# Large aggregation steps in another order with finer waits, `fc2` moved in the grapher, mixing unrolled with deeper rings

**Profiler page.** The page is one execution under the profiler, slowest core; times in us unless marked ns, Lnnn a source line. Parts: engine busy times, 40 slices in busy tenths (PEclk is TensorE's granted clock), DMA queues, the critical chain, the costliest instruction groups (busy, mean ns, idle before and its releaser), DMA issues. The chain is left out here.

```text
span 9376.8 us, 84057 instructions
## 1 busy us (share of the span) xinstructions
PE 6280.3 (67%) x26092; PEld 3162.9 (34%) x26286; DVE 5327.1 (57%) x5868; ACT 4362.6 (47%) x4790; POOL 3216.9 (34%) x1140
## 2 busy tenths in 40 slices
PE   7895666566666566676566623153998858988787
PEld 5671111111111111224211101142886546764453
DVE  2111888888888788442488666333222233575583
ACT  1223887788888788551488612101001211134445
POOL 0361888788888788000478302000000000000000
PEclk9997898889899888998888867566999978998898
DMA  7558111101210100456300212154657788943343
GB/s 124 140 188 226 19 19 27 54 27 18 36 18 19 63 27 10 134 152 114 94 1 10 65 55 44 32 96 129 103 90 134 164 168 149 233 120 126 117 119 130
DMA packets 1477062, 842.45 MB, mean 90 GB/s; under 512 B 638787, under 2 KB 1406041, under 8 KB 1462953
## 3 DMA queue, kind: packets, MB, share of 16 engines
q1 hardware_dynamic: 1261320, 718.06, 34.0%
q10 hardware_dynamic: 215456, 120.95, 5.5%
HBM read 534.22 MB, written 304.65 MB: 89 GB/s over the span
## 5 line engine op out<-in xcount | busy, mean ns | idle before, releaser
L1016 POOL TENSOR_TENSOR ag_D<-ag_X 128x2048 f32<-128x2048 f32 (+15 forms) x940 | 2909.9, 3111 | 1679.7 <-DMA ag_X<-h 1058.5
L1077 PE MATMUL ag_slot<-ag_S,ag_w 128*128 128x512 bf16 x4768 | 1422.4, 419 | 874.3 <-ACT ag_slot L1046 837.5
L1121 DVE TENSOR_TENSOR ag_J<-ag_J,ag_slot 128x1024 f32<-128x1024 f32 x1240 | 1514.2, 1221 | 279.7 <-PE ag_slot L1077 119.5
L1046 ACT ACTIVATE ag_slot<-ag_D 128x1024 f32<-128x1024 f32 x1280 | 1308.5, 1022 | 674.8 <-DVE ag_J L1128 619.7
L1128 DVE SCALAR_TENSOR_TENSOR ag_J<-ag_slot,ag_J 128x1024 f32<-128x1024 f32 (+14 forms) x1640 | 1539.2, 939 | 144.9 <-DVE ag_J L1121 6.4
L1030 ACT ACTIVATE ag_A<-ag_D 128x2048 f32<-128x2048 f32 x640 | 1212.2, 1894 | 0.1
L1077 PEld LDWEIGHTS ag_slot<-ag_S,ag_w 128*128 128x128 bf16 x4960 | 397.5, 103 | 2264.0 <-ACT ag_slot L1046 1881.9
L1070 PE MATMUL ag_dist<-ag_A,ag_given 128*32 128x512 f32 x5120 | 842.3, 736 | 455.9 <-ACT ag_A L1030 455.6
L255 PE MATMUL dc_ps<-dc_high,dc_w_high 128*128 128x512 f32 (+1 forms) x1056 | 424.6, 402 | 282.7 <-DVE dc_low L68 282.7
L1038 ACT ACTIVATE ag_S<-ag_dist,ag_limit 128x512 bf16<-128x512 f32 x640 | 486.3, 760 | 1.4 <-PE ag_dist L1070 1.4
L269 ACT ACTIVATE dc_out<-dc_ps,shift,scale 128x512 f32<-128x512 f32 (+1 forms) x88 | 67.3, 765 | 817.9 <-PE dc_ps L255 817.9
(11 more groups left out here) (208 smaller groups left out, 9845.4 us busy)
## 6 DMA issues: line engine op xcount, KB each, us to landing
ag_X<-h SPq DMA_DIRECT2D x18, 2048.0 KB, 13.0
xj<-ag_J SPq DMA_DIRECT2D x18, 2048.0 KB, 7.3
c_mul<-gated SPq DMA_DIRECT2D x64, 512.0 KB, 11.6
wa_x<-r SPq DMA_DIRECT2D x128, 256.0 KB, 2.9
u<-wa_x SPq DMA_DIRECT2D x128, 256.0 KB, 2.4
mn_x<-u SPq DMA_DIRECT2D x64, 512.0 KB, 5.3
cpe_band<-in_band SPq DMA_DIRECT2D x16, 1792.0 KB, 8.2
gr_hj<-h SPq DMA_DIRECT2D x168, 128.0 KB, 2.8
```

What stands on the lines that cost most here:

```text
L1016: pool.tensor_tensor(self.tile_part(self.d[u % self.DEPTH][:], u, piece), self.span(g, axis, there, there + hi - lo), self.span(g, axis, l ...
L1046: act.activation(self.slot[v % self.SLOTS][:].rearrange("c b s -> c (b s)"), self.d[u % self.DEPTH][:, h * self.SUB:(h + 1) * self.SUB], A ...
L1077: mm = self.nc.tensor.matmul(self.slot[v % self.SLOTS][:, b, :], self.w[:, weights + 2 * h + b, :], self.s[u % 3][:], start=False, stop=Tr ...
L1121: dve.tensor_tensor(best, best, new, ALU.max).then_inc(self.dve_steps, 1)
```

**Starting point.**

| | us |
|---|---|
| median of 3 runs | 9370.02 |
| lowest, highest | 9359.23, 9374.55 |
| profiled execution, own time | 9378.68 |
| its span, first to last instruction | 9376.8 |
| TensorE busy | 6280.3 (67%) |
| VectorE busy | 5327.1 (57%) |
| ScalarE busy | 4362.6 (47%) |
| GpSimd busy | 3216.9 (34%) |
| mean granted TensorE clock | 0.872 |

**Task.**

```python
# aggregation (per block; K = 4 at level 0, 2 below), h is the block's feature map
for axis in (rows, columns):
    for s in range(0, size, K):
        xr = roll(h, s, axis)
        dist = sum over channels of |h - xr|              # one value per pixel
        xj = maximum(xj, (xr - h) * (dist < threshold))
# grapher (rest of the block)
g = fc2(gelu(gc([h, xj])));  x1 = x + ls1 * g;  x2 = x1 + ls2 * ffn2(gelu(ffn1(x1)));  out = relu(enc(x2))
# mixing (in each of the two wavelet layers): over the 64 channels of every pixel
y = W u + b;  y = y - mean(y);  out = relu(lw * y / sqrt(mean(y * y) + eps) + lb)
```

**Modification.**

- Aggregation: VectorE takes both maxima of a unit, then both rolled steps. `touch` records for every step which rows and columns of which chunk's J it writes, and a step waits only for the last step before it that wrote part of the same area (`max_needs`, `roll_needs`). ScalarE's and TensorE's orders follow: copy 2u+1, copy 2u+2, abs u+2, sign u+1; and pad 2u+1, swap 2u, swap 2u+1, dist u+2, pad 2u+2.
- Grapher: `fc2` of s - 1 comes right behind `ffn1`, ahead of `gc` and `ffn2`.
- Mixing: no register loop. x exists three times, y four times, sq and z twice, `rep` has three banks. The variances of the four tiles go to four quarters of one bank by matmuls of 32 columns (`spread_out`), and `rep` reads one quarter of 32 rows. Each engine has an order of its own over steps s (below), and the selection matrix is smaller.

The diff, with lines left out; in the mixing mostly the new side is shown, the old one stands above.

```diff
--- before.py
+++ after.py
@@ -876,33 +876,42 @@
                 own = self.cut(chunks[c], 0, s, at + h * self.SUB, self.SUB) if axis == 0 else pieces
                 self.subs.append((own, h))
         self.max_at, self.end_at = [0] * len(self.subs), [0] * len(self.subs)
-        self.before_max, self.before_roll = [0] * len(self.subs), [0] * len(self.subs)
-        self.swaps_to = []
-        steps = swaps = 0
+        self.touched, self.max_needs, self.roll_needs, self.swaps_to = [], {}, {}, []
+        swaps = 0
         for v, rolled in self.order():
+            own = self.subs[v][0]
             if rolled:
-                self.before_roll[v] = steps
-                steps += len(self.subs[v][0])
-                self.end_at[v] = steps
+                self.roll_needs[v] = []
+                for lo, hi, there in own:
+                    self.roll_needs[v].append(self.touch(v, there, there + hi - lo))
             else:
-                self.before_max[v] = steps
-                steps += 1
-                self.max_at[v] = self.end_at[v] = steps
+                self.max_needs[v] = self.touch(v, own[0][0], own[-1][1])
+                self.max_at[v] = len(self.touched)
                 swaps += 0 if self.lone(v) else 1
                 self.swaps_to.append(swaps)
+            self.end_at[v] = len(self.touched)
+
+    def touch(self, v, lo, hi):
+
+        c, axis = self.units[v // 2][0:2]
+        half = self.chunks[c].rows // 2
+        rows, cols = ((lo, hi), (0, self.chunks[c].cols)) if axis == 0 else \
+            ((self.subs[v][1] * half, (self.subs[v][1] + 1) * half), (lo, hi))
+        needs = 0
+        for k, (e, r, w) in enumerate(self.touched):
+            if e == c and r[0] < rows[1] and rows[0] < r[1] and w[0] < cols[1] and cols[0] < w[1]:
+                needs = k + 1
+        self.touched.append((c, rows, cols))
+        return needs
 
     def order(self):
 
-        for v in range(len(self.subs)):
-            c = self.units[v // 2][0]
-            anew = c % 4 == 0 and self.chunks[c].given and v == 2 * self.first[c]
-            if anew and not self.lone(v - 1):
-                yield v - 1, True
-            yield v, False
-            if v >= 1 and not anew and not self.lone(v - 1):
-                yield v - 1, True
-        if not self.lone(len(self.subs) - 1):
-            yield len(self.subs) - 1, True
+        for u in range(len(self.units)):
+            yield 2 * u, False
+            yield 2 * u + 1, False
+            if not self.units[u][6]:
+                yield 2 * u, True
+                yield 2 * u + 1, True
 
     names = ("x_loaded_0", "x_loaded_1", "j_loaded_0", "j_loaded_1", "j_stored_0", "j_stored_1", "consts_loaded", "consts_made",
              "slots_opened", "diffed", "absed", "summed", "signed", "copied", "padded", "swapped", "dve_steps")
@@ -1023,6 +1032,7 @@
             self.act_abs(act, u)
         self.act_sign(act, 0)
         act.wait_ge(self.opened, 1)
+        self.act_copy(act, 0)
 
     def act_abs(self, act, u):
         act.wait_ge(self.diffed, self.diffs_to[u])
@@ -1047,10 +1057,11 @@
                        self.d[u % self.DEPTH][:, h * self.SUB:(h + 1) * self.SUB], ACT.Copy).then_inc(self.copied, 1)
 
     def act_unit(self, act, u):
-        self.act_copy(act, 2 * u)
+        self.act_copy(act, 2 * u + 1)
+        if u + 1 < len(self.units):
+            self.act_copy(act, 2 * u + 2)
         if u + self.LEAD < len(self.units):
             self.act_abs(act, u + self.LEAD)
-        self.act_copy(act, 2 * u + 1)
         if u + 1 < len(self.units):
             self.act_sign(act, u + 1)
 
@@ -1062,6 +1073,7 @@
         mm.then_inc(self.opened, 1)
         for u in range(min(self.LEAD, len(self.units))):
             self.pe_dist(pe, u)
+        self.pe_pad(pe, 0)
 
     def pe_dist(self, pe, u):
         pe.wait_ge(self.absed, u + 1)
@@ -1090,15 +1102,13 @@
         self.pe_add(v, 4, self.swapped)
 
     def pe_unit(self, pe, u):
-        self.pe_pad(pe, 2 * u)
-        self.pe_swap(pe, 2 * u - 1)
+        self.pe_pad(pe, 2 * u + 1)
+        self.pe_swap(pe, 2 * u)
+        self.pe_swap(pe, 2 * u + 1)
         if u + self.LEAD < len(self.units):
             self.pe_dist(pe, u + self.LEAD)
-        self.pe_pad(pe, 2 * u + 1)
-        self.pe_swap(pe, 2 * u)
-
-    def pe_end(self, pe):
-        self.pe_swap(pe, len(self.subs) - 1)
+        if u + 1 < len(self.units):
+            self.pe_pad(pe, 2 * u + 2)
 
     def dve_begin(self, dve):
         for k in range(3):
@@ -1113,7 +1123,7 @@
             else:
                 reach(dve, self.j_stored[c % 2], 16 * (c // 2))
         dve.wait_ge(self.padded, v + 1)
-        reach(dve, self.dve_steps, self.before_max[v])
+        reach(dve, self.dve_steps, self.max_needs[v])
         new, best = self.slot_part(v, own[0][0], own[-1][1]), self.best_part(v, own[0][0], own[-1][1])
         if fresh:
             dve.tensor_scalar(best, new, 0.0, None, ALU.max).then_inc(self.dve_steps, 1)
@@ -1124,7 +1134,7 @@
         dve.wait_ge(self.swapped, self.swaps_to[v])
         for k, (lo, hi, there) in enumerate(self.subs[v][0]):
             best = self.best_part(v, there, there + hi - lo)
-            dve.wait_ge(self.dve_steps, self.before_roll[v] + k)
+            reach(dve, self.dve_steps, self.roll_needs[v][k])
             dve.scalar_tensor_tensor(out=best, in0=self.slot_part(v, lo, hi), scalar=-1.0, in1=best, op0=ALU.mult, op1=ALU.max)\
                .then_inc(self.dve_steps, 1)
 
@@ -1287,12 +1296,12 @@
             for s in range(NB + 3):
                 if there(s - 2):
                     ffn1(s - 2)
+                if there(s - 1):
+                    fc2(s - 1)
                 if there(s):
                     gc(s)
                 if there(s - 3):
                     ffn2(s - 3)
-                if there(s - 1):
-                    fc2(s - 1)
 
@@ mix_norm @@
+    XR, YR, RR = 3, 4, 3
...
-        gather = sb("gather", [P, TB, P])
-        spread = sb("spread", [P, TB, P])
+        sel = sb("sel", [P, 32 + P])
-        x = [[sb(f"x{e}{p}", [P, cols]) for p in range(PAIRS)] for e in range(2)]
-        y = [[sb(f"y{e}{k}", [P, BANK]) for k in range(TB)] for e in range(2)]
-        sq = [sb(f"sq{k}", [P, BANK]) for k in range(TB)]
+        x = [[sb(f"x{e}{p}", [P, cols]) for p in range(PAIRS)] for e in range(XR)]
+        y = [[sb(f"y{e}{k}", [P, BANK]) for k in range(TB)] for e in range(YR)]
+        sq = [[sb(f"sq{e}{k}", [P, BANK]) for k in range(TB)] for e in range(2)]
-        z = [sb(f"z{k}", [P, BANK]) for k in range(TB)]
+        z = [[sb(f"z{e}{k}", [P, BANK]) for k in range(TB)] for e in range(2)]
-        var = [ps(f"var{e}") for e in range(2)]
-        rep = [ps(f"rep{k}") for k in range(2)]
+        var = ps("var")
+        rep = [ps(f"rep{k}") for k in range(RR)]
...
-        def paired(eng, front, back):
-
-            front(0, 0, 0)
-            front(1, 1, 0)
-            back(0, 0, 0)
-            with eng.Fori(1, batches // 2) as i:
-                front(i * 2, 0, i)
-                back(i * 2 - 1, 1, i - 1)
-                front(i * 2 + 1, 1, i)
-                back(i * 2, 0, i)
-            back(batches - 1, 1, batches // 2 - 1)
+        there = lambda b: 0 <= b < NB
+        quarter = lambda k: slice(32 * k, 32 * k + 32)
...
+            def load(b):
+                reach(sp, summed, (b - XR + 1) * TB)
                 for p in range(PAIRS):
+                    sp.dma_start(x[b % XR][p][:], src[p, :, b * cols:(b + 1) * cols]).then_inc(loaded[b % XR], 16)
+
+            def store(b):
+                sp.wait_ge(relued, (b + 1) * TB)
                 for p in range(PAIRS):
+                    sp.dma_start(dst[p, :, b * cols:(b + 1) * cols], out[b % 2][p][:].rearrange("c j s -> c (j s)"))\
+                      .then_inc(stored[b % 2], 16)
+
+            for s in range(NB + 5):
+                if there(s):
+                    load(s)
+                if there(s - 5):
+                    store(s - 5)
...
+            def front(b):
+                pe.wait_ge(loaded[b % XR], 32 * (b // XR + 1))
                 for k, (p, j) in enumerate(tiles):
+                    reach(pe, squared, (b - 1) * TB + k + 1)
+                    mm(acc[k][:], w[:], x[b % XR][p][:, j * BANK:(j + 1) * BANK], start=True, stop=True).then_inc(summed, 1)
+
+            def spread_out(b):
+                reach(pe, dev_made, b)
                 for k in range(TB):
+                    pe.wait_ge(squared, b * TB + k + 1)
+                    mm(var[quarter(k), :], sel[:, 0:32], sq[b % 2][k][:], start=True, stop=True).then_inc(var_summed, 1)
+
+            def back(b):
+                pe.wait_ge(inverted, b + 1)
                 for k in range(TB):
+                    at = b * TB + k
+                    reach(pe, normed, at - RR + 1)
+                    mm(rep[at % RR][:], sel[quarter(k), 32:32 + P], inv[b % 2][quarter(k), :], start=True, stop=True)\
```

(74 more changed lines are left out.)

80 lines of the change are left out of this document (16 added, 64 removed).

**After the run.** The edit saved 9.4% of the run time.

The changed kernel takes **8490.36 us** (8487.06 to 8492.28) where the kernel before, beside it on the same chip, takes 9367.6: ratio 0.9064, interval 0.9048 to 0.9079, 877 us less. The profiled execution is 8487.06 (span 8485.2), its granted clock 0.902 in place of 0.872. I had said 8570, from 443 + 140 + 218.

The account below looks back on a forecast made before the run. No engine was full: VectorE paced the aggregation, waits between engines held grapher and mixing. Gains 443 + 140 + 218 = 801 us, taken from 9378.7 or the median 9370.0, gave 8570 us; own range 8480 to 8740, 8 in 10 for 8400 to 8800.

Parts of the forecast that it names:

- 443 + 140 + 218: Predicted gains in us: large aggregations 443, graphers 140, both mixings 218; together 801.
- rival A: Aggregation: distance and padding never late, T = 4.6, 8450 us in all; chance 0.20.
- VectorE's steps: Aggregation: without the wait for the preceding step, steps start 1.14 us apart instead of 1.33.
- rival C: Aggregation: steps still wait for their predecessor's pipe, T stays, only grapher and mixing gain 358 us: 9012 us; chance 0.05.
- T: Aggregation: time per unit without half-size units, 5.54 us before; predicted 4.8, bounds 4.6 and 5.2.
- The loop: Aggregation: cycle over ScalarE, TensorE and VectorE through absolute value, distance and padding; 9.39 us per two units, 4.70 each at full clock.
- The 4.60 behind it: Aggregation: VectorE's own work per unit without the waits, 4.60 us.
- The clock's surcharge: Aggregation: TensorE partly at 1.2 GHz adds 0.2 us per unit if its share stays; half taken, T = 4.8.
- Rival B: Aggregation: the swap's wait takes the place of the one removed, T = 5.2, 8809 us in all; chance 0.12.
- Grapher: Graphers: moving `fc2` ahead saves 1.67 us in each of 84 blocks, `ffn2` alone covering VectorE's two steps; 140 us.
- Mixing: Mixings: batch falls from 15.26 to 8.4 us, ScalarE (8.2) the bound, TensorE close behind; 218 us for both.

Follow-up runs that it names:

- experiment 2: Changed kernel, large aggregation: GpSimd subtracting only half of each piece, 8497 us; separately the distance on half of the columns, 8434 us.
- experiment 3: Changed kernel, large aggregation: sign ahead of next absolute value, padding ahead of next distance: 8419 us alone; 8972 us with every VectorE step again waiting for its predecessor.
- experiment 1: Changed kernel, large aggregation: every VectorE step again waiting for the step before, 9094 us; separately the old engine orders with the new waits, 8635 us.
- experiment 4: Changed kernel with single parts of grapher and mixings undone or altered, three runs: 8667 us, 8521 us, and 8479 us (the last including the edit of experiment 3).

**Why the prediction came out as it did.**

The measured 8490 lies inside the forecast's own range of 8480 to 8740, 10 us above its lower end. As a number it is nearer to rival A's 8450 than to 8570, but A's condition did not hold: distance and padding are late (experiments 2 and 3).

*VectorE's steps* were right: 1.14 apart without the wait, 1.33 with it, and no step's needs name the step just before it. The section The DRAIN you can't avoid of "VectorE: DVE Perf Modes" in the Trainium skill, as rival C reads it, would have left T at 5.54; the trace and experiment 1 (0.64 and 1.00 per unit for the waits) decide against that here, and the section itself excepts a next instruction that is not held.

*The loop* was right in size and in place: 9.39 per two units worked out, 2 x 4.69 measured (the gaps, 0.10 per unit, are most of the 0.12 by which 4.69 lies above the 4.57 without the loop), and the distance (experiment 2) and the order (experiment 3) show that it was this loop and not GpSimd. The 4.60 behind it, VectorE's, was right too (4.57 to 4.59, experiment 3).

*The clock's surcharge* is the term that was mis-sized: 0.1 per unit in the sum, and T came out at 4.69, where the loop has 4.70 without it. (4.80 - 4.69) x 598 = 66 of the 67 us by which the aggregation's gain beat my 443; it is nearly the whole distance from 8570 to 8490. I took half of the share of 1.2 GHz that the stage had; the granted clock went to 0.97. My reason for a rise, and one of rival A's, was a denser TensorE, and the runs don't bear it out. The earlier trace rows already had a stage at 76% busy and 0.84, the mixing, beside the grapher that I took. And here are the stretches of level 0 with all the waits, without and with the edit of experiment 3:

```profile
930.00:3850.00 2920.00, 1855.75 (x7886) 337.36 (x8040) 2475.77 (x2332) 2317.33 (x2042) 2331.11 (x748) 0.90 0.13 27
```

```profile
930.00:3750.00 2820.00, 1880.72 (x8032) 371.43 (x8032) 2476.19 (x2332) 2315.74 (x2038) 2327.05 (x747) 0.88 0.13 28
```

The second does the same level's matmuls in 100 us less and was granted 0.88 where the first has 0.90. A busy share is no clean measure of density either, since a low clock stretches it (the distance's 1.94 in place of 1.07). Why the changed kernel was granted 0.97 stays open.

*Rival B* didn't come: TensorE's swaps are not what VectorE waits for. But its idea, a late TensorE that takes back the gain, is what the new order does when the waits stay (5.69), by the padding and not by the swap.

*Grapher*: 1.68 per block against 1.67. That `ffn2` alone covers VectorE's two steps is borne out to 0.05; `fc2` behind `gc` loses 0.16 all the same, at the start of `ffn2` (experiment 4).

*Mixing*: 8.21 against 8.4. ScalarE is the bound with TensorE close behind, as named, but that 8.21 meets the 8.2 of ScalarE's sum is luck. With `rep` of 128 rows the batch is 8.00, so ScalarE's own work takes no more than that. Its waits for `acc` in the first mixing, of the changed kernel and then of that run:

```profile
ACT mn_y L1864 <- PE mn_acc L1832: 22.9, 11, 18.0
```

```profile
ACT mn_y L1865 <- PE mn_acc L1832: 20.1, 6, 18.8
```

Without the longest, at the stage's start, 4.9 and 1.3 us are left, 0.3 and 0.1 per batch: 8.21 is some 8.0 of ScalarE and 0.2 of waiting for TensorE. I took 8.4 because TensorE might come one matmul after another. "TensorE: Matmul & The Clock Gate" of the Trainium skill, Part 3, has matmuls in distinct row groups run at the same time, and the trace agrees:

```profile
7973.50 1.13 PE L1845 MATMUL mn_rep<-mn_inv,mn_sel 32*128 32x512 f32 x6
```

```profile
8126.65 3.60 PE L1845 MATMUL mn_rep<-mn_inv,mn_sel 128*128 128x512 f32 x8
```

Three `rep` (two records each) in 1.13 us, where four of 128 rows took 3.60 in experiment 4. But the time didn't hang on it: with 128 rows the batch is 8.00.
